# Later score units, an earlier fetch of queries, and products that nobody reads, in a transformer layer on one core

### What does this kernel compute?

```python
def layer(x, w_qkv, b_qkv, w_out, b_out, W1, W2, W3):        # x: 4 x 512 x 256, float32
    a = layernorm(x)
    q, k, v = split(a @ w_qkv.T + b_qkv)                     # 16 heads of 16
    q, k = rope(q), rope(k)
    p = softmax(causal(q @ k.T / 4))
    x = x + layernorm((p @ v) @ w_out.T + b_out)
    h = layernorm(x)
    h = fwht(silu(h @ W1.T) * (h @ W3.T))                    # 1024 hidden, Walsh-Hadamard
    return x + layernorm(h @ W2.T)
```

### What was edited?

Three things. The table `UNITS_AFTER` moves the first units from chunk 1 of the feed-forward to chunks 2, 3 and 4; from chunk 5 on it is as before. The flag `EARLY_SEND` makes SP, for batches 1 to 3, fetch the first half's queries ahead of the second half's store. And `idle_products` issues products of the projection's weights with themselves, 512 columns each, into a bank that nobody reads until it is written anew: 6, 8, 8 and 4 of them in each mix (`i0` to `i3`), 16 in the last mix (`i4`), 8 and 6 around the first transposes, and two behind each of the last 16 units of batch 0.

```diff
-    v1 e2 c2 q2 R0 r1 R1 w0 R2 R3 t1 q3 w1 r2 e3 c3 N0 N1 N2 t2 r3 N3 t3 H0 L0 H1 L1 H2 L2 H3 L3 u0 u1
+    v1 e2 c2 q2 i0 R0 r1 R1 w0 R2 R3 t1 q3 w1 i1 r2 e3 c3 N0 N1 N2 t2 i2 r3 N3 t3 i3 H0 L0 H1 L1 H2 L2 H3 L3 u0 u1
...
-MIX_LAST = """o0 o1 d0 d1 n0 n1 l0 l1 o2 d2 y0 s0 n2 o3 y1 l2 d3 s1 n3 y2 v0 l3 y3 s2 s3 v1 R0 R1 w0 R2 R3 w1 N0
+MIX_LAST = """o0 o1 d0 d1 n0 n1 l0 l1 o2 d2 y0 s0 n2 o3 y1 l2 d3 s1 n3 y2 v0 l3 y3 i4 s2 s3 v1 R0 R1 w0 R2 R3 w1 N0
...
+IDLE = [6, 8, 8, 4, 16]
+IDLE_BANK = [1, 0, 0, 0, 0]
+IDLE_AFTER = [2, 3, 3, 3, 0]
...
-UNITS_AFTER = [(0, 0, 0), (3, 2, 0), (1, 3, 0), (4, 1, 0), (4, 0, 0), (4, 5, 0), (5, 6, 0), (4, 2, 0), (0, 0, 3)]
+UNITS_AFTER = [(0, 0, 0), (0, 0, 0), (1, 3, 0), (4, 3, 0), (4, 3, 0), (4, 5, 0), (5, 6, 0), (4, 2, 0), (0, 0, 3)]
...
-EARLY_SEND = (False, True)
+EARLY_SEND = (False, False)
...
+                    elif m[0] == "i":
+                        if order is MIX:
+                            pe.wait_ge(S["qk_copied"], (b + 1) * TILES + IDLE_AFTER[t])
+                        idle_products(IDLE_BANK[t], IDLE[t])
...
+            def idle_products(bank_no, count):
+
+                for _ in range(count):
+                    pe.matmul(ps[:, bank_no, :], wqkv_s[:, 0, 0, 0:P], wqkv_s[:, 0, 1, 0:512], start=True, stop=True)
...
+            pe.wait_ge(S["split_h"], 1)
+            idle_products(7, 8)
             pe.wait_ge(S["eye_in"], 16)
             for t in range(TILES):
                 turn_x(0, t)
+            idle_products(7, 6)
...
+                if n > N_UNITS - 17:
+                    if n == N_UNITS - 16:
+                        pe.wait_ge(S["transformed_l"], 1)
+                    idle_products(0, 2)
```

### What does the profiler show before the change?

The page is one execution under the profiler, slowest core; times in us unless marked ns, Lnnn a source line. Parts: engine busy times, 40 slices in busy tenths (PEclk is TensorE's granted clock), DMA queues, the critical chain, the costliest instruction groups (busy, mean ns, idle before and its releaser), DMA issues.

```text
span 513.8 us, 7874 instructions
## 1 busy us (share of the span) xinstructions
PE 418.3 (81%) x2880; PEld 346.8 (67%) x2880; DVE 281.8 (55%) x936; ACT 210.0 (41%) x302; POOL 162.6 (32%) x280
## 2 busy tenths in 40 slices
PE   1679787988569998988579998987769998966992
PEld 1569645557569986557479975566669875456992
DVE  7554693136716679246636686257446683164114
ACT  5453405842403317833313238823312338622222
POOL 4235002614302215624312216514222216412332
PEclk9979855999779999999789999999689999997998
DMA  7569700000792001100891002001990002000001
GB/s 236 193 142 197 154 1 0 3 1 0 161 236 55 1 1 42 42 0 1 185 241 28 1 1 82 1 1 50 207 153 1 2 1 83 2 1 1 1 0 42
DMA packets 31751, 32.76 MB, mean 64 GB/s; under 512 B 2400, under 2 KB 30816, under 8 KB 31712
## 3 DMA queue, kind: packets, MB, share of 16 engines
q1 hardware_dynamic: 31712, 32.25, 26.3%
HBM read 21.76 MB, written 10.49 MB: 63 GB/s over the span
## 4 chain that ended last, share of the span: by engine, by line
PE 56%; DVE 14%; DMA 10%; issue 8%; ACT 7%; SPq 4%; POOL 1%; DVEq 0%; ACTq 0%; POOLq 0%
PE ps L250 29%; PE ps L423 8%; PE ps L437 7%; DMA q_t<-qk_scratch 6%; PE ps L411 6%; ACT probs L623 5%; DVE masked_scores L879 3%; DMA qk_scratch<-qk_s 2%; SPq L291 2%; PE ps L465 1%; DMA raw_bias<-in_b_out 1%; DVE qk_s L840 1%; DVE xy L941 1%; PE ps L383 1%; DVE stats_h L826 1%
## 5 line engine op out<-in xcount | busy, mean ns | idle before, releaser
L879 DVE CUSTOM_DVE_ANT_0 masked_scores<-ps,mask_row 128x128 bf16<-128x128 f32 (+3 forms) x256 | 114.3, 488 | 61.2 <-PE ps L411 60.4
L250 PE MATMUL ps<-xt,w_s 128*128 128x256 f32 x768 | 114.2, 299 | 0.0
L250 PEld LDWEIGHTS ps<-xt,w_s 128*128 128x128 f32 x768 | 108.7, 207 | 0.5
L411 PE MATMUL ps<-k_t,q_t 96*128 96x128 f32 (+3 forms) x256 | 77.1, 380 | 19.1 <-DMA q_t<-qk_scratch 13.5
L762 POOL TENSOR_TENSOR hid_s<-gate,hid_s 128x512 fp32r<-128x512 f32 x32 | 41.1, 1283 | 152.7 <-ACT hid_s L635 152.7
L623 ACT ACTIVATE probs<-ps 128x1280 f32<-128x1280 f32 x64 | 76.6, 1246 | 12.2 <-PE ps L423 10.8
L411 PEld LDWEIGHTS ps<-k_t,q_t 96*128 96x128 f32 x256 | 47.0, 214 | 33.1 <-DVE maxima L879 17.1
L423 PEld LDWEIGHTS ps<-q_t,k_t 128*128 128x128 f32 x256 | 45.5, 202 | 34.0 <-ACT probs L623 17.4
L423 PE MATMUL ps<-q_t,k_t 128*128 128x512 f32 (+3 forms) x256 | 57.8, 353 | 7.0 <-ACT probs L623 5.4
L250 PE MATMUL ps<-w_s,hid_s 128*128 128x256 f32 x384 | 58.1, 289 | 2.5 <-POOL hid_s L762 2.5
L629 ACT ACTIVATE gate<-ps 128x512 f32<-128x512 f32 x32 | 19.1, 597 | 98.2 <-PE ps L250 98.2
(11 more groups left out here) (99 smaller groups left out, 483.4 us busy)
## 6 DMA issues: line engine op xcount, KB each, us to landing
qk_scratch<-qk_s SPq DMA_DIRECT2D x16, 512.0 KB, 4.6
k_t<-qk_scratch SPq DMA_DIRECT2D x48, 128.0 KB, 4.4
q_t<-qk_scratch SPq DMA_DIRECT2D x24, 256.0 KB, 7.1
xa<-in_x SPq DMA_DIRECT2D x4, 512.0 KB, 8.3
xy<-in_x SPq DMA_DIRECT2D x4, 512.0 KB, 3.5
out<-xy SPq DMA_DIRECT2D x8, 256.0 KB, 2.2
o_t<-in_w SPq DMA_DIRECT2D x1, 1024.0 KB, 9.9
raw_w<-in_w SPq DMA_DIRECT2D x1, 1024.0 KB, 8.3
```

What stands on the lines that cost most here:

```text
L250: ins = eng.matmul(o, lhs(i), rhs(j), start=first and n == 0, stop=last and n == 2, skip_group_check=skip)
L411: ins = pe.matmul(o[:, i * keys:(i + 1) * keys], q_t[0:QK_ROWS, h // 2, qt * P:qt * P + P], k_t[0:QK_ROWS, h, 0:keys], start=(i == 0), sto ...
L879: ins = dve.tensor_tensor_reduce(masked_scores[:, SCORE_NO[n] % 2, i * keys:(i + 1) * keys], ps[:, banks[n], i * keys:(i + 1) * keys], mas ...
```

### What were the times without the change?

| | us |
|---|---|
| median of two runs | 520.23 |
| the two runs | 519.75, 520.71 |
| profiled execution | 515.58 |
| its span, first to last instruction | 513.8 |
| its mean granted TensorE clock, share of full | 0.917 |

### What happened to the run time?

Change in run time: -3.2%.

| | before | after |
|---|---|---|
| median, us (before measured again beside it) | 517.69 | 501.77 |
| lowest to highest | 516.07 to 523.43 | 500.36 to 503.2 |
| ratio, 95% interval | | 0.9679, 0.9646 to 0.9713 |
| profiled execution, us | 515.58 | 502.44 |
| its span | 513.8 | 500.7 |

The kernel is 3.2% faster. The ratio makes a gain of 16.7 us of 520.2 (0.0321 x 520.2), where 19.0 were forecast. The two profiled executions differ by 13.1 us, and a split of that span shows where they lie. To the first values product of batch 0: 91.45 before, 93.10 after, 1.65 lost. From there to the start of the last batch's attention: 333.41 before (424.86 - 91.45), 317.78 after (410.88 - 93.10), 15.63 gained; these are the three turns. From there to the end: 88.9 before, 89.8 after, 0.9 lost.

A forecast was written before the change was run, and what follows sets the result against it. The prediction held the kernel bound by TensorE: its computing, waits and half-clock work. Gains of 16.8 + 1.6 - 0.3 + 0.9 = 19.0 us off 520.2 gave 501.2 us, forecast range 494 to 507 (chance 0.76), overall 494 to 511.

The forecast's parts named there:

- The turns: Three loop turns mixing one batch's feed-forward with the next's projections: gains of 6.5, 4.7 and 5.6, together 16.8 us.
- The stretch to up 5: From a feed-forward's first product to the first of its sixth up chunk: 27.2 us, from 33.71, 31.93 and 32.77.
- unit 10's wait: In down 2, score unit 10 waits for ACT to copy out the turned maxima: 1.6 us lost, bounds 0 and 2.6.
- Early queries: Fetching the first half's queries ahead of the second half's store in each turn only adds margin: no gain of its own.
- The price: Second half's keys issued at some 264.2, not 259.80; cost 0, up to 2 us a turn if off by seven.
- Fillers in the turn: Products put mostly into waits around the turn's transposes, holding the clock: cost 0, plus or minus 0.5 us a turn.
- The first rival: The clock falls inside the turn despite the fillers: 510.7 us, range 507 to 513, chance 0.14.
- the row of 297 to 300: Profile stretch mid feed-forward, before the change: granted clock 1.00 though TensorE is busy only 2.08 of 3 us.
- Start: Fillers around the first transposes let the first 512-wide projections run at the fast pace: 1.6 us gained, bounds 0 and 1.6.
- Unit fillers: Two fillers behind each of batch 0's last 16 units: 2.2 us lost, 1.9 gained in a warm first attention.
- Last batch: 16 fillers in a 4.97 us wait keep the first up products warm: up to 1.5 us, taken as 0.9 gained.
- The base: Starting time 520.2 us, median of two timed runs; the profiled execution took 515.58, 4.65 us less, unexplained by the trace.

The follow-up runs named there:

- The crossed runs: Eight kernels, before and after included, varying unit table, order of sends and fillers in the turn; medians from 501.65 to 523.2 us.

### Why was the prediction right, and where it was not?

- **The turns (16.8 forecast).** 15.6 us measured in the spans: the mechanism held. The stretch to up 5 is 27.7 where the sum gave 27.2; unit 10's wait is 1.44 us a turn where the estimate was 1.6. The clock is 1.00 in all three turns, as assumed, and so it is in the seven other kernels that have later units and the fillers in the turn (95 to 410 us of each).
- **What the 16.8 was put down to.** The prediction added up waits, unit work and clock as if each part brought its own share. The crossed runs show that it is no sum: fillers alone 0, the new table with early queries but no fillers in the turn 13.6 us (521.1 to 507.54), the old table with early queries and a held clock as much as the whole change (501.65). What the kernels near 502 us have in common is that the first up products and unit 0 of each turn all run at full clock.
- **Early queries (0 by themselves).** Right with the new table (502.25 against 501.77), not with the old one, which the prediction did not ask. The price was as told, if smaller: the second half's keys are issued 10.8 us after the queries' issue (247.44 to 258.23), and unit 13 (274.09) waits for nothing.
- **Fillers in the turn (cost 0).** They lie in the waits for the rotation, as forecast, and hold the clock. The feed-forward starts 55.4 us after the attention with them (85.56 to 140.94) and 55.7 without (86.57 to 142.30), so they cost nothing, and removing them costs 5.6 us in the turns. The first rival is 9.5 us above the forecast; so its mechanism exists where the waits are left open, and in the turns the fillers avert it.
- **Short waits and the clock.** Through waits of 0.19 to 1.44 us in the turn the granted clock stayed at 1.00 (250 to 255, and 90 to 425 as a whole). The Trainium skill, "TensorE: Matmul & The Clock Gate", section "A second HAM failure mode: psum-queue depth-cycling", tells of such short idles making the clock swing; in this turn they did not. In the last batch of the same execution waits of 1.32 and 1.26 us were followed by half clock (0.52 from 454 to 457). So the row of 297 to 300, on which the forecast relied, held for the turns and not for every short wait.
- **Start (1.6 gained): the step that failed.** "Queries, keys and their store follow on that chain" holds to the issue of the first store (27.45 in place of 28.26) and no further. The end of this stage is set by the landing of the second half's queries, which varies from 57.02 to 60.84 between kernels with the same start; the run without these fillers shows no loss. The prediction costed the products and not the wait behind them.
- **Unit fillers (2.2 lost, 1.9 gained).** From unit 13 to the attention 2.3 us lost (58.55 to 85.56 against 57.26 to 81.94), and 2.0 gained from there to the first values (7.54 against 9.51). Net 0.3, as forecast, against the kernel before. Against this kernel without them the cost is 1.8 (27.0 in place of 25.2 us from unit 13 to the attention) and the gain only 1.1 (turn of 108.4 in place of 109.6), and the run without them is 1.2 us faster: the cold first attention that they avert costs less here than the term had.
- **Last batch (0.9 gained): missed.** 0.9 lost in the profiled execution. The clock fell inside the first up products (0.58 from 455 to 458), 7.49 us for 48 in place of 6.87, and again at the last 12, 2.73 in place of 1.70. The prediction named the condition ("if the 3 us that stay idle don't undo it") and took the gain. With the same holes the clock stayed in some kernels and fell in others, so the loss is one draw of several; over the eleven traces this stage takes 89.2 us on average, against 88.9 before and 90.4 without these fillers, one trace each. What makes the clock fall in one execution and not in the next stays open.
- **The base.** The forecast of 501.2 met 501.77 partly by luck in the base: the kernel before gave medians of 517.7 to 521.1 in five sets of runs, so the 4.65 us between profile and median are its spread. By the ratio, 16.7 us were gained of 19.0 forecast. Between the two profiled executions it is 13.1, and the 5.9 missing are 1.2 in the turns (15.6 for 16.8), 2.9 in the first batch (1.65 lost for 1.6 - 0.3 gained) and 1.8 in the last (0.9 lost for 0.9 gained).

### What carries over to other kernels?

In this kernel's turns, fillers that nobody reads paid only where they reached to the end of a wait, or where what followed had nothing to wait for: products made faster ahead of a transfer that still has to land only lengthen the wait, and the clock is lost there. So ask for each wait whether TensorE comes out of it cold, and price the cold work behind it, not the wait alone; removing the wait and filling it to its end then gave the same 501.7 us here. A part that looks worthless beside the others should be tried without them before it is called so. And where the clock falls in some executions only, as in the last batch here, one trace before and one after don't price a change.

### What did the runs show of the hardware?

- Waits of about 2 us tipped the clock in some turns and not in others: 2.12, 2.16 and 1.77 us were followed by cold products, 2.08 us was not. In the last batch, two waits of about 1.3 us each were followed by cold products in eight of eleven kernels with the same code, and by warm ones in three. What decides is open.
- In the twelve executions of the kernel after, the mean granted clock is 0.964 to 0.980, and the time broadly goes with it: the four longest (502.85 to 503.2 us) are at 0.964, the four shortest (500.36 to 501.01) at 0.970 to 0.980.
- From 8.6 to 12.4 us the granted clock is given as 1.00, yet eight 512-column fillers took 3.78 us, 0.47 each, twice the 0.23 of later ones. In the first microseconds the durations tell the pace, and the clock's row does not.
- The same transfers of the first batch took 29.2 to 31.4 us from the issue of the first store to the landing of the last queries, in twelve kernels with the same start.
